# Softmax attention: second batch's projection beside the first maxima, parts copied and subtracted as separate steps, four normalised tiles, turned groups kept in the outputs' room

**Profiler page.** One profiled execution on the slowest core, in us unless ns is written; L12 is line 12 of the kernel. 1 busy time (PEld: TensorE's weight loads), 2 busy tenths in 40 slices (PEclk: granted clock), 3 DMA queues, 4 the chain that ended last, 5 costly groups with the idle time before them and its releaser, 6 DMA issues. The chain is left out here.

```text
span 3149.0 us, 62227 instructions
## 1 busy us (share of the span) xinstructions
PE 3007.4 (96%) x24412; PEld 1992.3 (63%) x24412; DVE 2435.5 (77%) x4822; ACT 2055.1 (65%) x3775; POOL 529.6 (17%) x608
## 2 busy tenths in 40 slices
PE   7999979997999989988999999999999999997998
PEld 6899968876899979964344333334333333344998
DVE  7533568965433589967888999999999999983987
ACT  5544535545544556642777888887888888877665
POOL 3322325543322322210000000000000000000222
PEclk9999989998999999988899999999999999999999
DMA  4211120002211100004104030200303030000000
GB/s 131 86 41 38 52 68 2 2 2 77 87 41 37 53 19 1 1 17 103 27 20 68 2 42 2 34 10 2 42 2 42 2 42 2 2 2 1 14 21 21
DMA packets 60259, 99.39 MB, mean 32 GB/s; under 512 B 7569, under 2 KB 43585, under 8 KB 57281
## 3 DMA queue, kind: packets, MB, share of 16 engines
q1 hardware_dynamic: 53632, 78.10, 11.3%
q0 software_dynamic: 6336, 17.31, 1.7%
HBM read 64.84 MB, written 30.41 MB: 30 GB/s over the span
## 5 line engine op out<-in xcount | busy, mean ns | idle before, releaser
L2386 DVE TENSOR_REDUCE smxp<-psum 128x1 f32<-128x512 f32 x2048 | 1258.6, 681 | 35.5 <-PE psum L2233 34.1
L2343 ACT ACTIVATE spr<-psum 128x512 f32<-128x512 f32 x2048 | 1114.5, 596 | 224.3 <-PE psum L2257 177.3
L2233 PE MATMUL psum<-sks,sqs 48*128 48x512 f32 x2048 | 766.8, 455 | 5.4 <-DVE spart L2378 3.0
L2257 PE MATMUL psum<-sqs,sks 50*128 50x512 f32 x2048 | 756.3, 454 | 0.0
L2274 PE MATMUL psum<-spr,sv 128*32 128x256 f32 x8192 | 660.5, 394 | 11.1 <-ACT sot L2352 8.6
L2233 PEld LDWEIGHTS psum<-sks,sqs 48*128 48x128 f32 x2048 | 313.7, 187 | 421.0 <-issue 394.9
L2274 PEld LDWEIGHTS psum<-spr,sv 128*32 128x32 f32 x8192 | 163.2, 108 | 382.2 <-ACT spr L2343 290.0
L2257 PEld LDWEIGHTS psum<-sqs,sks 50*128 50x128 f32 x2048 | 303.5, 186 | 16.4 <-issue 9.5
L1915 POOL MEMSET fhqb<- 128x64 f32 x3 | 0.3, 152 | 1490.3 <-POOLq L2143 1490.3
L547 PE MATMUL psum<-w_a,hsa_hi 128*128 (+1 forms) x1056 | 193.4, 281 | 0.9 <-DVE hsa_lo L804 0.8
L547 PE MATMUL psum<-w_b,hsb_hi 128*128 (+1 forms) x1056 | 192.6, 281 | 0.0
(11 more groups left out here) (427 smaller groups left out, 5831.4 us busy)
## 6 DMA issues: line engine op xcount, KB each, us to landing
sks<-q_parts SPq DMA_DIRECT2D x42, 256.0 KB, 9.0
sqs<-q_parts SPq DMA_DIRECT2D x42, 256.0 KB, 19.7
q_parts<-spart SPq DMA_DIRECT2D x16, 512.0 KB, 2.7
x<-in_L_attn_x_dram SPq DMA_DIRECT2D x8, 512.0 KB, 7.4
yoa<-in_L_ffn_w_dram SPq DMA_DIRECT2D x16, 256.0 KB, 2.6
xga<-f_sorted_a SPq DMA_DIRECT2D x8, 512.0 KB, 3.8
f_routed_a<-yoa SPq DMA_DIRECT2D x8, 512.0 KB, 2.9
yob<-in_L_ffn_w_dram SPq DMA_DIRECT2D x16, 256.0 KB, 2.7
```

Source lines behind the costliest of these rows:

```text
L2233: e.matmul(bank(what), QS[n % 2][rows, pr, q0:q0 + P], KS[n % 2][rows, pr, jc * GW:(jc + 1) * GW], start=True, stop=True, tile_position=(H ...
L2257: e.matmul(out, KS[n % 2][rows, pr, jt * P:(jt + 1) * P], QS[n % 2][rows, pr, ic * GW:(ic + 1) * GW], start=True, stop=True, tile_position ...
L2343: e.activation(PR[j % 2][:, HEAD[i], :], src, ACT.Exp, scale=float(DH) ** -0.5).then_inc(*done.up)
L2386: e.tensor_reduce(out[:, pr, i, jc, a:a + 1], bank(what), AX.X, ALU.max).then_inc(*pm_free[use[what] % 4].up)
```

**Starting point.**

- median time, 3 runs: 3146.13 us
- time of the profiled execution: 3150.74 us
- its span: 3149.0 us
- PE (TensorE) busy: 3007.4 us, 96%
- DVE (VectorE) busy: 2435.5 us, 77%
- ACT (ScalarE) busy: 2055.1 us, 65%
- maxima on DVE (L2386): 1258.6 us in 2048 reductions
- exponentials on ACT (L2343): 1114.5 us in 2048

**Task.**

```python
def _L1_attn_ref(x, W_qkv, W_o):
    b, n, _ = x.shape                      # 2, 2048; F = 256, H = 16, DH = 16
    qkv = (x @ W_qkv.T).reshape(b, n, H, DH).transpose(0, 2, 1, 3)
    score = jax.nn.softmax(jnp.einsum('bhif,bhjf->bhij', qkv, qkv) / SQRT_D, axis=-1)
    attn = jnp.einsum('bhij,bhjf->bihf', score, qkv)
    out = attn.reshape(b, n, F) @ W_o.T
    return out
...
x = x + _L1_attn_ref(_layernorm(x, axis=-1), L1_attn_W_qkv, L1_attn_W_o)
```

**Patch.** The projection of the second batch leaves the units and is interleaved with the first 84 maxima, behind what is left of the first batch's projection; 56 steps are spread evenly over the 84 maxima. Its transposed tiles go into the room of the attention's outputs (XT0, the memory of AO), and the single buffer XT goes. Values, and the second batch's turned tiles, use the three score banks in place of the spare ones, and parts use the bank of the sums. The subtraction of a part becomes a step of its own ("low"), placed later in the list than the part. There are four buffers for normalised tiles where there were two. The semaphore counts of the shared banks start at the numbers of these steps (IN_SCORES, IN_SUMS).

```diff
-                BEHIND = 5
+                BEHIND, NXN = 5, 4
                 LEAD = MPU // 4 + BEHIND - 1
-                XN, XT = ring(scope, "sxn", [P, D], 2), sb("sxT", [P, KD, GW], scope=scope)
+                XN = ring(scope, "sxn", [P, D], NXN)
...
-                    return XT0[:, g] if b == 0 else XT[:]
+                    return XT0[:, g]
...
                 def first_keys():
 
-                    for t in range(TB + 2):
+                    for t in range(TB + NXN - 1):
                         if t < TB:
                             yield ("norm", 0, t)
+                        t -= NXN - 3
+                        g, i = divmod(t - 2, GT)
+                        if g >= 1 and i == 1:
+                            yield ("low", 0, g - 1, 0)
+                            yield ("stack", 0, g - 1)
                         if t >= 2:
                             yield ("turn", 0, t - 2)
-                        g, i = divmod(t - 2, GT)
                         if g >= 0 and i == GT - 1:
                             yield ("parts", 0, g, 0)
-                            if g:
-                                yield ("stack", 0, g - 1)
+                    yield ("low", 0, IC - 1, 0)
                     yield ("stack", 0, IC - 1)
+
+                def amid_maxima():
+
+                    for g in range(IC):
+                        for t in range(GT + 3 * g, GT + 3 * g + 3):
+                            yield ("value", 0, t)
+                        yield ("parts", 0, g, 1)
+                    for t in range(GT):
+                        yield ("turn", 1, t)
+                    for g in range(IC):
+                        for i in range(GT):
+                            if i % 2 == 0:
+                                yield ("parts", 1, g, i // 2)
+                            yield ("value", 1, g * GT + i)
+                            if g + 1 < IC:
+                                yield ("turn", 1, (g + 1) * GT + i)
 
...
-                def project_steps(b):
-
-                    for g in range(IC):
-                        for t in range(g * GT, (g + 1) * GT):
-                            yield ("norm", b, t)
-                            yield ("turn", b, t)
-                        for o in range(KD):
-                            yield ("parts", b, g, o)
-                        for t in range(g * GT, (g + 1) * GT):
-                            yield ("value", b, t)
...
+                IN_SCORES, IN_SUMS = 3 * TB, 2 * KD * IC
...
-                    late = iter([("value", 0, t) for t in range(GT, TB)] + [("parts", 0, g, 1) for g in range(IC)])
+                    late, count = amid_maxima(), TB - GT + IC + 2 * TB + KD * IC
+                    normal, owed = -1, None
                     for m in range(MPU + LEAD):
                         if m > MPU and m % MPU == BEHIND:
                             yield ("extremes", m // MPU - 1)
                         yield ("max", m)
-                        if m % 4 == 3:
-                            yield from itertools.islice(late, 1)
+                        if owed and m > owed[0]:
+                            yield owed[1]
+                            owed = None
+                        for what in itertools.islice(late, (m + 1) * count // (MPU + LEAD) - m * count // (MPU + LEAD)):
+                            if what[0] == "parts":
+                                if owed:
+                                    yield owed[1]
+                                owed = m + 1, ("low", *what[1:])
+                            if what == ("value", 0, TB - 1):
+                                for normal in range(NXN):
+                                    yield ("norm", 1, normal)
+                            yield what
+                            if what[0] == "turn" and normal + 1 < TB:
+                                normal += 1
+                                yield ("norm", 1, normal)
+                    if owed:
+                        yield owed[1]
                     m = MPU + LEAD
-                    aside = iter(())
                     for u in range(UNITS):
                         b, g, ic = u // (NG * IC), u // IC % NG, u % IC
                         if ic == 0:
-                            if g == NG - 1:
-                                yield from aside
                             if u // IC + 1 < nb * NG:
                                 yield ("stack", u // IC + 1, None)
-                        if (g, ic) == (0, 1) and b + 1 < nb:
-                            aside = project_steps(b + 1)
...
-                            if jt > 0:
-                                yield from itertools.islice(aside, 1)
...
+                def in_scores(what):
+
+                    return what[0] == "value" or what[0] == "turn" and what[1] == 1
+
+                def in_sums(what):
+
+                    return what[0] == "parts"
...
                 def bank(key):
-                    return spare[use[key] % 4]
+
+                    if in_sums(key):
+                        return po
+                    return st[use_st[key] % 3] if in_scores(key) else spare[use[key] % 4]
 
                 def read(key):
 
-                    return pm_free[use[key] % 4](use[key] // 4 + 1)
+                    if in_sums(key):
+                        return ot_ok(use_po[key] + 1)
+                    return exp_ok(use_st[key] + 1) if in_scores(key) else pm_free[use[key] % 4](use[key] // 4 + 1)
 
                 def made(key):
-                    return pm_in(use[key] + 1)
+
+                    if in_sums(key):
+                        return pv_ok(use_po[key] + 1)
+                    return st_ok(use_st[key] + 1) if in_scores(key) else pm_in(use[key] + 1)
+
...
-                            if kind == "parts":
+                            if kind == "low":
                                 b, g, o = at
                                 col, i = b * L + g * GW, part_buffer(b, g, o)
-                                e.wait_ge(*read(what))
...
                         def free(key):
+                            if in_sums(key):
+                                if use_po[key]:
+                                    e.wait_ge(*ot_ok(use_po[key]))
+                                return
+                            if in_scores(key):
+                                if use_st[key] >= 3:
+                                    e.wait_ge(*exp_ok(use_st[key] - 2))
+                                return
                             k = use[key]
...
-                                if b and t and t % GT == 0:
-                                    e.wait_ge(*made(("value", b, t - 1)))
+                                if b and t % GT == 0:
+                                    e.wait_ge(*made(("value", 0, t + GT - 1)))
+                                    e.wait_ge(*made(("parts", 0, t // GT, 1)))
...
                                 n = at[0] * TB + at[1]
-                                if n >= 2:
-                                    e.wait_ge(*made(("turn", (n - 2) // TB, (n - 2) % TB)))
-                                normalise(e, n, XN[n % 2][:]).then_inc(*xn_ok.up)
-                            if kind == "parts":
+                                if n >= NXN:
+                                    e.wait_ge(*made(("turn", (n - NXN) // TB, (n - NXN) % TB)))
+                                normalise(e, n, XN[n % NXN][:]).then_inc(*xn_ok.up)
+                            if kind == "low":
                                 b, g, o = at
                                 i = part_buffer(b, g, o)
                                 e.wait_ge(*part0(part_number(b, g, o) + 1))
-                                e.tensor_tensor(PART[i][:, 1, :], bank(what), PART[i][:, 0, :].bitcast(F32),
-                                                ALU.subtract).then_inc(*pm_free[use[what] % 4].up)
+                                e.tensor_tensor(PART[i][:, 1, :], po, PART[i][:, 0, :].bitcast(F32),
+                                                ALU.subtract).then_inc(*ot_ok.up)
```

More of the change, by code:

```diff
@@ L2047, in fourth, with halves_done, sums_read @@
                     return j >= LAST and i == HG - 1
+                IN_SCORES, IN_SUMS = 3 * TB, 2 * KD * IC
                 def score_number(j, i):
-                    return j * HG + i - max(j - LAST, 0)
+                    return IN_SCORES + j * HG + i - max(j - LAST, 0)
                 def exps_before(j):
-                    return j * HG - max(j - LAST, 0)
+                    return IN_SCORES + j * HG - max(j - LAST, 0)
+                def halves_done(n):
+                    return IN_SUMS + n
+                def sums_read(u):
+                    return IN_SUMS + u
                 def stacked(n):
@@ L2125, in plan, with read_up @@
                         yield ("wo", nb - 1, t)
-                use = {}
-                for what in plan():
-                    if what[0] in ("turn", "parts", "value", "extremes", "max", "tail", "ao", "wo") or (
```

(60 more changed lines are left out.)

**Forecast.** VectorE's maxima pace the plain loop of scores; TensorE is full where projection is mixed in and would pace the stretch of first maxima. Terms: -39 + 29 - 11 - 3 = -24 us, giving 3122 us, range 3105 to 3135 us.

**After the run.** The edit hardly moved the run time (-0.43%).

The kernel after takes 3131.92 us (median of 5 runs, 3129.86 to 3133.98), the kernel before 3145.28 us in the same comparison (3141.76 to 3147.32): 13.4 us less, ratio 0.9957 with an interval of 0.9944 to 0.9970. In a second comparison it took 3131.74 us against 3143.71 us, ratio 0.9969 (0.9959 to 0.9980). The forecast was 3122 us, 24 us less, within 3105 to 3135 us.

The account below looks back on a forecast made before the run.

Parts of the forecast that it names:

- Projection taken away beside the scores: Second batch's projection no longer mixed in beside the scores, where TensorE is full and VectorE waits: about 39 us less.
- The same work amid the maxima: Projection added among the first 84 maxima: stretch goes from 56 us to about 82 plus 3 us of stalls, +29 us.
- The clock: Maxima alone before the first scores bring half clock, costing about 11 us; projection spread through them keeps full clock.
- The first keys: At the first keys, four normalised tiles and subtractions put later remove some waits: perhaps 3 us less.
- The forecast's other side: TensorE too idle amid the maxima, half clock, 82 us become up to 164, time near 3195 us; slower: chance 0.05.

**Why the prediction was right in direction and too large in size.**

The main cause of the 13.4 us: the second batch's projection was moved from beside the scores, where it cost 37.7 us, to among the first maxima, where it costs about 28 us at full clock. TensorE sets the pace in both places, so the move saves only the TensorE time that stood idle in the new place. The stretch of the first maxima used to take 56.4 us, paced by VectorE. TensorE needed an estimated 38 of them (84 maxima at 0.43 us a pair, 12 values at 1.06 us, 4 parts at 1.89 us, each from its start to the start of the next step), so 18 us were idle. The moved steps, another 38 us by the same reading, filled them; but 6 us went to maxima that now stand alone and hold TensorE as long as a pair, and 2 us to waits. What remains of the 18 us is 10.

That TensorE sets the pace in either place is shown: 16 value products computed a second time lengthened the loop of the scores by 13.6 us when put beside the scores, and the stretch of the maxima by 13.8 us when put there. That VectorE no longer matters there is shown as well: 16 more normalisations, 6.5 us of VectorE time, cost nothing (0.9963 of the kernel before, against 0.9957 and 0.9969 without them).

**Projection taken away beside the scores, forecast 39 us.** Right: 37.7 us. Counting the exponentials that are missing in a window, against the rate of the plain loop, gave the price of the mixed-in work within 1.3 us.

**The same work amid the maxima, forecast 29 us more.** Right at full clock, and by offsetting errors: in the one profiled execution of this order whose clock was full all through the stretch, that of the new kernel with the old order of the first keys, the stretch took 84.2 us against 56.4 us, 28 us more. The maximum was sized too small: 0.24 us is its share of a run of them, but a maximum standing alone between projection steps holds TensorE 0.43 us, as long as a pair, and 56 places with one or two of them take 24 us where the forecast had 20. The other steps were sized some 3 us too large, because their listed lengths (1.13 us for a value) run on past the start of the next step (1.06 us), and so were the stalls (3 us, where less than 2 are left). Putting the projection behind every second maximum, so that pairs stay together, brought the time to 3120.82 us, about 8 us below the kernel after by the ratios. At full clock the stretch took 79.4 and 81.2 us with pairs (and the turned tiles spread) against 84.2, so the order itself gave 3 to 5 us of that, and the rest may be the clock. The Trainium skill's page "TensorE: Matmul & The Clock Gate", in the table of its section "Why this matters for your kernels", says that a matmul over 32 of the array's rows takes as long alone as one over all 128, and that the gain comes from running several of them at once in different row groups. The trace agrees for a maximum's 48 rows, with 0.43 us for one and for two, beside 0.48 us for each of the four matmuls of a part, which use all rows.

**The clock, forecast 11 us less.** This is the step that failed. Its first half held: in the kernel before, the granted clock fell to 0.50 about 4 us into the maxima that end the stretch with no other work between them, and stayed there through the first scores, from about 1477 to 1518 us; putting products that nothing reads in between kept the clock at 1.00 and made the kernel before 7 us faster (ratio 0.9977, 0.9965 to 0.9988). The size was read from one execution whose half clock was longer than in the others: its first unit took 55.6 us, that of two other executions of the same order 50.1 and 52.8 us, and 42.2 us at full clock. Its second half did not hold: projection among all the maxima did not keep the clock up. In the two profiled executions of the kernel after, the clock fell to 0.50 in a new place amid the maxima (for about 17 and 3 us, from about 1453 us on) and once more at the first scores (for about 7 and 14 us). Measured against the times at full clock, 84.2 us for the stretch and 42.2 us for the first unit, these two lost 14 and 10 us; three executions with the old order of maxima and scores lost 13, 8 and 11 us. So the term of 11 us came to about nothing. What let the clock fall amid the maxima is not settled. In both executions it fell right behind four turned tiles in a row, but with the old order of the first keys the same four in a row left it at 1.00, and with them spread it still dipped (0.83 from 1450 to 1460 us).

**The first keys, forecast 3 us less.** Not contradicted by the times, which are too coarse to confirm it: with this order alone the kernel before took 1 us less (5 less to 3 more), and without it the kernel after took 2 us more. In the traces the first maximum comes 6 to 9 us earlier, and where the other 4 to 8 us go isn't settled. In the profiled executions half-clock periods of another length follow, which differ from execution to execution as well.

The sum with the measured terms: -38 + 28 - 2 + 0 = -12 us, against 13.4 us less measured, and 12.0 in the second comparison. The forecast's other side, half clock through the whole stretch and a time near 3195 us, did not happen here (by its own terms, 82 us on top of 3122, it would have been some 3204 us). But it is near: with the first batch's own values and parts behind every fifth maximum instead of every fourth, the kernel before ran most of its stretch at half clock in the profiled execution and was 9 to 10 us slower (3152.42 us).

The order can be improved without other work: with the maxima in pairs, the first turned tiles spread, and the exponential's table loaded at the start, the kernel took 3118.88 us, 0.9926 of before (0.9911 to 0.9941), below both the kernel before and the kernel after.

**What to carry to other kernels.**

Before moving work into the shadow of another engine, add up the idle time of the engine that has to do it in the new place. If that engine sets the pace in both places, the most that can be gained is that idle time (here 18 us, of which 10 were won), not the price of the work in the old place (38 us). Keep matmuls that share the array by rows next to each other when other work is put between them. And don't book a gain from a clock that one profile shows at half: compare several executions, and test it with filler matmuls.

**What the runs showed of the hardware that was not expected.**

The granted clock fell although TensorE had something in every slice: with a value tile behind every fourth maximum it stayed at 1.00 from 1430 to 1460 us, with one behind every fifth it was 0.50 from 1440 to 1480 us, in one profiled execution of each. The profile counted TensorE as 90% to 92% busy in the first and 93% to 96% in the second, since a matmul at half clock counts as longer (a maximum's 0.74 us on average instead of 0.50, one of a value's four 0.65 instead of 0.41). So the busy share alone does not show the loss; the granted clock beside it does.

More work can be faster: seven value products whose result nobody reads, in idle TensorE time, made the kernel before 7 us faster. They also narrowed its runs, from 3137.03 to 3156.17 us without them (23 runs) to 3133.92 to 3138.89 us with them (12 runs). Without them the mean granted clock of a run goes with its time, from 0.982 in the fastest run to 0.975 in the slowest; with them it is 0.984 or 0.985 in all. So a good part of the spread between executions of this kernel comes from the clock around the first scores.
